# Moving the later expert results into the second layer, splitting its first product into three bf16 parts, and reordering one group of the third layer

**Profile.** One profiled execution on the slowest core, in us unless ns is written; L12 is line 12 of the kernel. 1 busy time (PEld: TensorE's weight loads), 2 busy tenths in 40 slices (PEclk: granted clock), 3 DMA queues, 4 the chain that ended last, 5 costly groups with the idle time before them and its releaser, 6 DMA issues. The chain is left out here.

```text
span 1543.6 us, 21525 instructions
## 1 busy us (share of the span) xinstructions
PE 1314.4 (85%) x7251; PEld 817.0 (53%) x7251; DVE 893.6 (58%) x1792; ACT 549.5 (36%) x917; POOL 366.1 (24%) x346
## 2 busy tenths in 40 slices
PE   5676988898889566999999978999767789999997
PEld 3444645554655354666666734545453355544564
DVE  6777666656666885213202358898877453456334
ACT  2455356535644650222212223433422213233311
POOL 3167211221257321200220022202117100000035
PEclk9896999999989766999999989999858899999999
DMA  9232213121323221200000070000002101111113
GB/s 358 61 111 93 56 39 110 56 56 45 103 60 96 78 71 45 67 0 1 0 0 0 0 245 1 0 1 0 1 1 94 38 28 35 35 41 51 57 48 119
DMA packets 72081, 88.86 MB, mean 58 GB/s; under 512 B 19174, under 2 KB 55334, under 8 KB 71337
## 3 DMA queue, kind: packets, MB, share of 16 engines
q1 hardware_dynamic: 65836, 70.78, 14.5%
q0 software_dynamic: 6144, 16.79, 3.4%
HBM read 61.14 MB, written 26.38 MB: 57 GB/s over the span
## 5 line engine op out<-in xcount | busy, mean ns | idle before, releaser
L399 PE MATMUL l_banks<-l_xnT,all_region_a 128*128 128x512 f32 x288 | 129.9, 604 | 0.0
L915 POOL TENSOR_TENSOR all_region_b<-all_region_b,l_lc 128x512 f32<-128x512 f32 x64 | 89.5, 1419 | 100.3 <-DMA all_region_b<-l_lc_rows 100.0
L1882 PE MATMUL l_banks<-l_xnT,mid_region_c 128*128 128x512 f32 (+1 forms) x192 | 91.1, 625 | 11.2 <-DVE l_xnT L2111 9.6
L399 PEld LDWEIGHTS l_banks<-l_xnT,all_region_a 128*128 128x128 f32 x288 | 54.9, 194 | 62.1 <-issue 60.9
L399 PE MATMUL l_banks<-all_region_b,l_xp 128*32 128x32 f32 x2048 | 33.2, 211 | 52.8 <-DVE all_region_b L1191 52.6
L399 PE MATMUL l_banks<-all_region_a,all_xa 128*128 x234 | 70.9, 430 | 3.7 <-DVEq L1250 2.8
L747 ACT ACTIVATE all_region_b<-all_region_b 128x512 f32<-128x512 f32 x64 | 69.2, 1081 | 6.6 <-PE l_banks L399 2.4
L1882 PEld LDWEIGHTS l_banks<-l_xnT,mid_region_c 128*128 128x128 f32 (+1 forms) x192 | 35.8, 192 | 58.8 <-issue 48.3
L399 PEld LDWEIGHTS l_banks<-all_region_b,l_xp 128*32 128x32 f32 x2048 | 27.7, 123 | 73.2 <-DVE all_region_b L1191 47.0
L2780 POOL TENSOR_TENSOR l_rstd<-l_moments,all_neg_half 128x4 f32<-128x4 f32 x12 | 12.4, 1032 | 219.2 <-DVE l_moments L2840 219.2
L1752 DVE TENSOR_TENSOR all_x<-all_x,l_banks 128x512 f32<-128x512 f32 x8 | 5.5, 687 | 100.4 <-PE l_banks L1547 100.4
(11 more groups left out here) (464 smaller groups left out, 2889.3 us busy)
## 6 DMA issues: line engine op xcount, KB each, us to landing
all_region_b<-l_lc_rows SPq DMA_DIRECT2D x256, 64.0 KB
all_xa<-slots_in SPq DMA_DIRECT2D x39, 128.0 KB, 2.1
slots_out<-all_xa SPq DMA_DIRECT2D x39, 128.0 KB, 1.8
mid_vector_rows<-slots_in SPq DMA_DIRECT2D x39, 128.0 KB, 2.1
slots_out<-all_region_a SPq DMA_DIRECT2D x39, 128.0 KB, 1.7
slots_in<-l_xp SPq DMA_DIRECT2D x4, 1024.0 KB, 12.7
all_region_a<-l_gate_up SPq DMA_DIRECT2D x1, 4096.0 KB, 14.4
all_x<-x SPq DMA_DIRECT2D x4, 512.0 KB, 5.6
```

The source lines that it names most:

```text
L399: return nc.tensor.matmul(out, lhsT, rhs, start=start, stop=stop, **kw)
L915: nc.gpsimd.tensor_tensor(bc[:, k, :, :], bc[:, k, :, :], spread(lc[:, c, heads], 1, BLK), ALU.subtract).then_inc(dd_ready.sem, 1)
L1882: return nc.tensor.matmul(out, lhsT, rhs, start=start, stop=stop)
```

**Starting point.**

| | us |
|---|---|
| median of three runs | 1543.33 (1542.57 to 1545.08) |
| the profiled execution's own time | 1545.31 |
| its span | 1543.6 |
| PE busy | 1314.4 (85%) |
| DVE busy | 893.6 (58%) |
| ACT busy | 549.5 (36%) |
| POOL busy | 366.1 (24%) |

**Reference program.**

```python
# first layer: a state-space branch plus experts
topk_w, topk_ids = jax.lax.top_k(probs, TOPK)                # 2 of 8 experts for each token
...
routed = jnp.einsum('te,eth->th', combine, eo)
x = x + _L0_attn_ref(xn, ...) + _L0_ffn_ref(xn, ...)
# second layer: attention plus a ternary feed-forward
xn = _layernorm(x, axis=-1)
w_ternary = jnp.clip(jnp.round(w / scale), -1.0, 1.0)
h = jnp.einsum('bsd,fd->bsf', x, w1q) + b1                    # 256 -> 1024, w1q is -1, 0 or 1
h = jax.nn.gelu(h, approximate=False)
return jnp.einsum('bsf,df->bsd', h, w2q) + b2
# third layer: a decaying scan over time, plus a gated feed-forward of 704 hidden units
q2 = jnp.maximum(cw, kt)
...
out = x + jnp.einsum('bth,hd->btd', r * wkv, Wo)
gate = jax.nn.silu(_qlinear(x, wq_gate, s_gate)); up = _qlinear(x, wq_up, s_up)
return _qlinear(gate * up, wq_down, s_down)
```

**Patch.** In the first layer only the results of tiles 0 to 3 are still fetched and added. Those of tiles 4 to 15 are fetched at the start of the second layer's GpSimd program into `region_b`, and added on VectorE in the second layer's first two halves; statistics of a group of tiles follow its additions. `slot_u` and `share` move to memory that outlives the first layer. The first feed-forward product takes the ternary weights in bf16 (exact) and `xn` as three bf16 parts, each the rounding of what the parts ahead of it left. In the third layer's last group the products k, v and r come ahead of the fourth gated block on PE and ScalarE, and on VectorE that block's multiplication comes after the scan's exponents.

```diff
@@ first layer: gpsimd fetch, and its places
             if t == 0:
                 jobs.wait_filled(pool, 0, ("xT", GROUPS - 1, DK - 1))
-            if t == GT // 2:
                 for i in range(2):
                     pool.wait_ge(moe.oe_out[i], 16 * ((MOE_TILES - i + 1) // 2))
...
             if g == GROUPS - 1:
-                for t in (*range(GT // 2), *range(2 * GT, 3 * GT)):
+                for t in range(GT):
                     fetch(t)
             differences(g, 0)
-            if g == GROUPS - 1:
-                for t in range(3 * GT, 4 * GT):
-                    fetch(t)
...
-                elif g == GROUPS - 2:
-                    for t in range(GT // 2, 2 * GT):
-                        fetch(t)
@@ first layer: vector, in each chunk (the same for 1, 2 and 3)
-                if g == GROUPS - 1:
-                    add(4 * c + 0)
+                if (g, c) == (GROUPS - 1, 0):
+                    add(0)
@@ second layer
+    w1_b = sb("w1_b", [P, DK, FFN_BLK * P], BF16)
+    xb = sb("xb", [P, 3, DK, GROUP], BF16)
+    rest = pT[:, 0, :, :].rearrange("p t q -> p (t q)").rearrange("p (k n) -> p k n", k=DK)
+    got = [mem.region_b[:, i * DIM:(i + 1) * DIM] for i in range(TOP_K * (TILES - GT))]
...
+                pe.wait_ge(parts_ready.sem, parts_ready.done(b, hf))
                 for f in range(FFN_BLK):
                     jobs.wait_room(pe, b, ("f", hf, f))
                     for k in range(DK):
-                        last = mm(jobs.bank(("f", hf, f)), w.w1[:, k, f * P:(f + 1) * P],
-                                  xnT[:, k, at0:at0 + GROUP], k == 0, k == DK - 1)
+                        for i in range(3):
+                            last = mm(jobs.bank(("f", hf, f)), w1_b[:, k, f * P:(f + 1) * P], xb[:, i, k, :],
+                                      k == 0 and i == 0, k == DK - 1 and i == 2)
@@ second layer: gpsimd
+        fetch(1)
         pool.wait_ge(mem.row_ready, 16)
...
+        power(1)
+        add_bias(0, 0)
+        fetch(2)
+        fetch(3)
+        power(2)
+        power(3)
+        add_bias(0, 1)
+        for hf in range(HALVES):
+            add_bias(1, hf)
@@ second layer: vector
+        def add_chosen(n):
+            for i in range(TOP_K):
+                for t in range(n * GT, (n + 1) * GT):
+                    if i == 0:
+                        dve.wait_ge(mem.moe.fetched[t], 16 * TOP_K)
+                    last = nc.vector.scalar_tensor_tensor(out=x[:, t, :], in0=got[TOP_K * (t - GT) + i],
+                                                          scalar=mem.share[:, i, t:t + 1], in1=x[:, t, :],
+                                                          op0=ALU.mult, op1=ALU.add)
...
         dve.sem_inc(xn_ready.sem, 1)
-        statistics(1)
...
+                dve.wait_ge(xnT_act.sem, xnT_act.done(b, hf))
+                xh = xnT[:, :, hf * GROUP:(hf + 1) * GROUP]
+                nc.vector.tensor_copy(xb[:, 0, :, :], xh)
+                if b == 0 and hf == 0:
+                    nc.vector.tensor_copy(w1_b[:, :, :], w.w1)
+                dve.drain()
+                nc.vector.tensor_tensor(rest, xh, xb[:, 0, :, :], ALU.subtract)
+                dve.drain()
+                nc.vector.tensor_copy(xb[:, 1, :, :], rest)
+                dve.drain()
+                nc.vector.tensor_tensor(xb[:, 2, :, :], rest, xb[:, 1, :, :], ALU.subtract).then_inc(
+                    parts_ready.sem, 1)
...
                     if b == 0 and hf == 0:
-                        statistics(2)
-                        statistics(3)
+                        add_chosen(1)
+                        statistics(1)
+                    if b == 0 and hf == 1:
+                        for n in (2, 3):
+                            add_chosen(n)
+                            statistics(n)
@@ third layer: tensor (scalar the same; on vector after exponents(g))
-            hidden(g, 3)
+            if g + 1 < groups:
+                hidden(g, 3)
             time_mix(g, 0, "k", w.k)
             time_mix(g, 1, "v", w.v)
             time_mix(g, 2, "r", w.r)
+            if g + 1 == groups:
+                hidden(g, 3)
             hidden(g, 4)
             hidden(g, 5)
```

More of the change, by code:

```diff
@@ L181, in layer0 @@
     slot_f = sb("slot_f", [P, TOP_K, TILES])
-    slot_u = sb("slot_u", [P, TOP_K, TILES], U32)
+    slot_u, share = mem.slot_u, mem.share
     owner = sb("owner", [P, MOE_TILES], I32)
-    share = sb("share", [P, TOP_K, TILES])
     tanh = sb("tanh", [P, 2, P])
@@ L203, in layer0 @@
     xn = xa[:, 0:GT, :]
-    got = [xa[:, i, :] for i in range(TILES)]
-    got += [w.gate_up[:, N_EXP + i, :] for i in range(N_EXP)] + [w.down[:, SHARED + i, :] for i in range(N_EXP)]
+    got = [xa[:, i, :] for i in range(TOP_K * GT)]
     xg = [xa[:, 8 + i, :] for i in range(3)]
@@ L1379, in _ @@
                     tile_step(f)
-                if g == GROUPS - 1:
-                    add(4 * c + 1)
+                if (g, c) == (GROUPS - 1, 0):
+                    add(1)
                 if c == 0:
@@ L1390, in _ @@
                     tile_step(f)
-                if g == GROUPS - 1:
-                    add(4 * c + 2)
+                if (g, c) == (GROUPS - 1, 0):
+                    add(2)
                 if c + 1 < NCH:
@@ L1403, in _ @@
                     tile_step(f)
-                if g == GROUPS - 1:
-                    add(4 * c + 3)
+                if (g, c) == (GROUPS - 1, 0):
+                    add(3)
                 if c == 0:
@@ L1527, in layer1 @@
     xnT_act = Event(sem("l1_xnT_act"), HALVES)
+    parts_ready = Event(sem("l1_parts_ready"), HALVES)
     bias_added = Event(sem("l1_bias_added"), HALVES)
@@ L1672, in _, with fetch, power @@
     def _(pool):
-        for n in range(1, TILES // GT):
+        def fetch(n):
+            for t in range(n * GT, (n + 1) * GT):
+                for i in range(TOP_K):
+                    nc.gpsimd.indirect_dma_start(got[TOP_K * (t - GT) + i], None, mem.slots_out,
+                                                 bass.IndirectOffsetOnAxis(mem.slot_u[:, i, t:t + 1], 0)).then_inc(
+                        mem.moe.fetched[t], 16)
+        def power(n):
             pool.wait_ge(moments_ready.sem, moments_ready.done(0, n))
@@ L1677, in _, with add_bias @@
                 rstd_ready.sem, 1)
+        def add_bias(b, hf):
+            pool.wait_ge(xn_ready.sem, xn_ready.done(b, hf))
+            xg = x[:, (b * HALVES + hf) * GT:(b * HALVES + hf + 1) * GT, :]
+            nc.gpsimd.tensor_tensor(xg, xg, spread(bias_row[:, :], 1, GT), ALU.add).then_inc(bias_added.sem, 1)
+        fetch(1)
         pool.wait_ge(mem.row_ready, 16)
@@ L1715, in statistics @@
                 moments_ready.sem, 1)
+        def add_chosen(n):
+            for i in range(TOP_K):
+                for t in range(n * GT, (n + 1) * GT):
+                    if i == 0:
[3 more added lines that the diff above has]
+                                                          op0=ALU.mult, op1=ALU.add)
+                    if i == 1:
+                        last.then_inc(mem.moe.added, 1)
+                dve.drain()
         def norm(b, hf):
@@ L1842, in layer2 @@
             names += [("o", g - 1, t) for t in range(GT // 2)]
-        names += [("g", g, 3), ("u", g, 3)]
-        names += [(name, g, n) for name in ("k", "v", "r") for n in range(DK)]
+        fourth = [("g", g, 3), ("u", g, 3)]
+        mixes = [(name, g, n) for name in ("k", "v", "r") for n in range(DK)]
+        names += mixes + fourth if g == groups - 1 else fourth + mixes
         names += [(name, g, u) for u in (4, 5) for name in ("g", "u")]
@@ L1997, in _ @@
             silu(g, 2)
-            silu(g, 3)
+            if g + 1 < groups:
+                silu(g, 3)
             if g > 0:
@@ L3260, in start_up @@
     mem.xa = sb("xa", [P, TILES, DIM])
+    mem.slot_u = sb("slot_u", [P, TOP_K, TILES], U32)
+    mem.share = sb("share", [P, TOP_K, TILES])
     mem.region_a = sb("region_a", [P, 13088])
```

**After the run.** Run time went down by 1.3%.

The kernel after takes 1524.16 us (median of 6 runs, 1521.49 to 1526.06) against 1543.90 us before on the same chip (1542.31 to 1545.37): ratio 0.9871, 95% interval 0.9858 to 0.9884. Timed once more on another occasion it took 1523.77 against 1545.01 us, ratio 0.9870 (0.9853 to 0.9886).

What follows compares the result with a forecast made beforehand. It took TensorE to bound the second layer and DVE to set the pace in the first layer's last group. 1543.3 - 13.9 - 9 - 1, with 0.6 us given back for new waits, made about 1520 us, range 1510 to 1531.

Steps and rivals of the forecast that it cites:

- The product's price: Second layer's first feed-forward product: a bf16 product costs a quarter of an fp32 one, 0.217 us, saving 13.9 us.
- The higher bound: Same product: 0.263 us per bf16 product, from a 421 ns record less 158 of overlap; only about 5 us saved.
- The strongest way to slower: Same product: bf16 occupies PE like one fp32 record, 0.434 us; about 1561 us; chance of slower 0.05.
- The splits hidden behind other products: Second layer: four splits on DVE, some 4 us each, hidden behind about 7 us of other products.
- The statistics' place: Second layer: statistics no longer stand ahead of the first transpose, saving 1 us.
- The additions on VectorE's path: First layer's last group: 4 us each from second and third chunks, 2 from the fourth; 9 us in all.
- The third layer's order worth nothing: Third layer: ScalarE's wait for the sixth block eats the scan's earlier start; gain 0.

**Why the prediction was right.**

The forecast was 1520 us (range 1510 to 1531) as 13.9 us from the cheaper product, 9 from the additions, 1 from the statistics' place and nothing from the third layer. Measured were 1524.16 us, with 19.7 us won. The mechanism was right; that the first layer's 9 us came out as 8.8 is in part luck, as two sizes were off (2.9 us where I had 4, 4.1 where I had 2) and a cost of 1.6 us that I had not seen went against them.

**Main cause.** Two causes account for the gain, the cheaper product for the larger part. With the bf16 product alone the kernel took 1528.4 us against 1544.3, and its second layer was 14.0 us shorter. With the fetches, additions and statistics moved alone it took 1536.0 us. The ratios 0.990 and 0.9946, times 1.0003 for the third layer's order, give 0.985, where the whole change measured 0.987; each carries an interval of about 0.0015, so an interaction of the parts of some 3 us is neither shown nor excluded.

**The product's price: right.** I took a bf16 product at a quarter of an fp32 one, 0.217 us; it took 0.219 (41.2 us for 188 recorded), and 14.0 us were won where I had 13.9. With the product changed alone, 48 of its records took 10.52 us in one stream, so their starts lie (10.52 - 0.379) / 47 = 0.216 us apart; the 32 fp32 records of the same place took 13.90 us before, (13.90 - 0.592) / 31 = 0.429 us apart, two to a product. The higher bound that I drew from a bf16 record of contraction 3 (421 ns, less 158 of overlap: 0.263 us) was not reached: a record here lasts 379 ns and occupies PE for 219, an overlap of 160. The overlap was sized well, but the 421 ns were a mean over two clock levels. Shortest, median and longest of its six records in the kernel before:

```profile
L2500 PE MATMUL l_banks<-l_gu_bias,l_ones_b x6: 384/385/603, 1237.5 to 1297.6; 3*128 x6
```

Five of them last 384 or 385 ns and one, at 1274.97 us where the granted clock was 0.50, lasts 603. From 385 ns the bound would have been 0.227 us a product, close to what was measured. The strongest way to slower, a bf16 product that holds PE like one fp32 record (0.434 us, 1561 us in all), is refuted by the 0.219 us.

The Trainium skill, page "TensorE: Matmul & The Clock Gate", section "Single matmul latency", gives (398 + N) / 2.4 ns for a bf16 product at the full clock, 379 ns for N = 512, and the trace agrees: 379. As the profile models the ends of matmuls, that is no independent check; the starts are. The same page of the Trainium skill, section "Back-to-back issue gap", has about 131 ns as the sustained spacing at N = 512 and 216 for an isolated gap; here the measurement decides for the second, 216 ns from start to start in an unbroken stream of weight loads and products.

**The splits hidden behind other products: right.** The splits of a half took about 4 us on VectorE (5.2 in the first, with the weights' conversion) against some 7 us of q and v products on PE, and PE went from the v product to the bf16 group without idle time with the product changed alone. In the kernel after it loses about 0.2 us there, over all four halves. These are PE's lines of after, from the first layer's last products on:

```profile
599.33 1.96 PE L1555 MATMUL l_banks<-all_ident,all_xa 128*128 128x128 f32 x8 [5.14 <-DVEq L1756]
602.16 6.52 PE L1545 MATMUL l_banks<-l_xnT,all_xa 128*128 128x512 f32 x8 [0.87 <-ACT l_xnT L1634]
608.52 3.62 PE L1545 MATMUL l_banks<-all_xa,l_xnT 128*128 128x256 f32 x16
612.18 10.31 PE L1545 MATMUL l_banks<-l_xb,l_w_b 128*128 128x512 bf16 x47
623.35 14.08 PE L1545 MATMUL l_banks<-all_region_a,l_hT 128*128 128x256 f32 x64 [0.85 <-ACT l_hT L1643]
```

and the same places of before:

```profile
610.98 1.97 PE L1557 MATMUL l_banks<-all_ident,all_xa 128*128 128x128 f32 x8 [6.79 <-DVEq L1727]
...
620.06 3.62 PE L1547 MATMUL l_banks<-all_xa,l_xnT 128*128 128x256 f32 x16
623.52 13.90 PE L1547 MATMUL l_banks<-l_xnT,all_region_a 128*128 128x512 f32 x32
638.27 14.07 PE L1547 MATMUL l_banks<-all_region_a,l_hT 128*128 128x256 f32 x64 [0.85 <-ACT l_hT L1643]
```

From the v product's start to the second feed-forward product's start it took 18.21 us before (638.27 - 620.06) and takes 14.83 after (623.35 - 608.52): 3.4 us a half, 13.5 in four.

**The statistics' place: right in kind, small.** I had 1 us for statistics no longer ahead of the first transposed copy. PE's wait at the layer's start fell from 6.79 to 5.14 us, 1.65 us; with the move alone it is 5.14 too, with the product alone 6.79. With the 13.5 that makes 15.2 of the 15.4 us by which the second layer got shorter; the moved additions (10.5 us of VectorE's time there) cost it nothing that can be read. With the move alone the layer was 3.0 us shorter: the same 1.65 us, and 1.0 us by its first q product, which took 5.43 us there, 6.41 before and 6.52 after, against 3.7 at the full clock in the next half. The granted clock was 0.67 in that stretch with the move alone and 0.56 and 0.55 in the others, so this microsecond is the clock's and not the move's.

**The additions on VectorE's path: right, with two sizes off.** I had 4, 4 and 2 us for the last three chunks and set the whole at 9; measured were 8.8 us in the last group. The three chunks took 22.7, 25.6 and 18.0 us and take 19.2, 22.8 and 14.0: 3.5, 2.9 and 4.1 us, 10.5 together, less 1.6 lost ahead of them. Leaving the additions out of the computation, with fetches and waits in place, gave 9.6 us by itself, so they and not the fetches were the cost. Why a second chunk with 5.9 us of additions gives only 3.5: the first pair lasted 2.73 us and not 1.04 beside GpSimd's subtractions (532.5 to 538.7 us); pairs with GpSimd idle took 1.04. After, that slowdown isn't gone but falls on the next VectorE instructions, a strip multiplication of 1.76 us instead of 0.69; and PE's fixed work at the chunk's end lets VectorE wait 1.1 us longer.

The fourth chunk's 4.1 us are twice what I had from PE's own wait, and about half of them belong to the clock. The kernel with the move alone has the same first layer, and its fourth chunk takes 15.97 us, 2.1 less than before. The fourth chunk with the move alone and then in after (window, length, busy us of PE, PEld, DVE, ACT and POOL, granted clock, DMA share, GB/s):

```profile
572.12:588.09 15.97, 12.49 (x193) 9.32 (x194) 6.07 (x14) 1.23 (x2) 1.82 (x2) 0.57 0.01 2
572.38:586.35 13.97, 10.34 (x193) 7.55 (x194) 6.07 (x14) 1.23 (x2) 1.81 (x2) 0.76 0.01 2
```

VectorE does the same 6.07 us in both, and PE's same work takes 2.15 us longer at 0.57 than at 0.76. Both traces of after have 13.97 us there; why the clock came out higher is not shown. With the move alone, and so at the lower clock, the whole group is 7.2 us shorter and not 8.8.

**What the forecast missed: +1.6 us ahead of the chunks.** It put no price on the fetches' leaving GpSimd. From group 3's beginning to its second chunk it took 66.7 us before and takes 68.3. The fetches that left GpSimd's program let its four subtractions start at 481.45 us instead of 488.82, amid VectorE's convolution. GpSimd in after:

```profile
480.08 1.35 POOL L940 DMA_INDIRECT all_xa<-slots_out,all_slot_u  x1 [0.30 <-issue]
481.45 4.93 POOL L913 TENSOR_TENSOR all_region_b<-all_region_b,l_lc 128x512 f32<-128x512 f32 x4
```

and PE in after, some microseconds later:

```profile
493.28 1.97 PE L397 MATMUL l_banks<-all_region_a,l_hT 128*128 128x256 f32 x8 [1.53 <-DVEq L1138]
```

A VectorE scalar instruction of 0.49 us lasted from 481.56 to 486.67, 0.3 us past the end of GpSimd's stretch (486.38); the hidden block behind it came late and PE waited 1.53 us where it had no wait before. The kernel with the move alone shows the same 5.11 us, and the one with the additions left out, where the fetches kept their place, has 66.7 us in that part: the cost is the fetches' move. The Trainium skill, page "SBUF — State Buffer", section "Who interferes with whom", says that VectorE and GpSimd share a port pair under an exclusive lock, held for a whole instruction; the trace agrees with the blocking, though this instruction stood through four of GpSimd's and not one. It is not always so: in the kernel before, the same kind of instruction met two such subtractions at 186.35 us and was done after 0.83 us, and the two took 3.22 us together instead of some 2.5.

**The third layer's order worth nothing: right.** I argued that ScalarE takes the exponentials only behind the sixth block, whose time PE's unchanged total sets. With the new order alone the scan started 1.0 us sooner, the exponentials, for which ScalarE waits, started 205.6 us into the layer instead of 205.5, and the kernel took 1544.4 us against 1544.3.

**Why 1524 and not 1520.** The two stretches that the change touches gave 24.2 us, within a microsecond of the forecast's 24; the medians gave 19.7. The rest lies where no code changed. In the first pair of traces the fourth layer took 3.0 us more (420.2 against 417.2), with granted clocks (shares of 2.4 GHz) of 0.73 to 0.74 in three windows where before had 0.83 to 0.91. The kernel after, profiled again, had the clocks of before there and 416.3 us, while the kernel before, profiled again, was 5.2 us longer than the first time. So this part differs between executions. The second trace of after is the exception among them: its execution took 1518.17 us, and the other 11 of that kernel took 1521.49 to 1526.06, as the first traced one (1523.21) did. So most executions seem to have lost the same few microseconds as the first traced one. The timed ones have no traces, and whether they lose them in the fourth layer, and whether the kernel after meets the lower clock there more often than the kernel before, stays open.

**What to carry to other kernels.**

Where weights are exact in bf16, three bf16 products of the split operand cost about three quarters of one fp32 product on TensorE (here 3 x 0.219 against 0.869 us). The gain is the kernel's if the layer is bound by TensorE and the splitting engine has the time ahead of the product, here some 4 us per half. Work on the engine that sets the pace of one layer is worth moving to a layer in which that engine idles, but not all of its time comes back: here 16.0 us of additions left the three chunks, and leaving them out won 9.6. Look also at what the engine that loses a filler now starts sooner: here GpSimd's subtractions slid onto VectorE's convolution. A mean duration taken from few records can mix two clock levels; look at the shortest, the median and the longest before building a bound on it. An earlier start on one engine is worth nothing where the next one still waits for a product whose place in the queue has the same total ahead of it.

**What the runs showed of the hardware that was not expected.**

- A VectorE scalar instruction over 128x512 fp32 took 5.11 us instead of 0.49 while GpSimd ran four subtractions (4.93 us), and 5.11 and 5.09 in two more traces with the same move. A tensor-tensor multiplication beside the same kind of GpSimd work went from 0.69 to 1.76 us only.
- The same program has the fourth layer at 420.2 and at 416.3 us, and over all eight traces that unchanged stretch ranges from 413.9 to 420.2 us; the time up to group 3, in the five traces of the four kernels that share that code, ranges from 461.4 to 466.4 us. The stretches that the change did not touch thus vary by 5.0 to 6.3 us, a quarter to a third of the change's gain, while the second layer, at a mean clock of 0.98, repeated within 0.1 us in the two traces of after.
